# A recommendation tower in fp32: step 0's samples in one row of eight gathers, W1 in ten pieces, step 1's scratch ahead of step 0's diagonal

## Chip, cores, metric

One core of one Trainium2 chip. The time is device microseconds of one launch. The profile is one execution taken by the hardware profiler; its engines are PE (TensorE; PEld is its weight load), DVE (VectorE), ACT (ScalarE), POOL (GpSimd) and SP (SyncE, which here only issues DMAs).

## What is computed

512 samples have 39 ids each; each id picks a row of 16 numbers from one of 39 tables. Three cross layers follow, then a small dense network on the sums. Cut to what matters:

```python
e = stack([tbl_f[ids[:, f]] for f in range(39)], axis=1)      # 512 x 39 x 16
xk, outs = e, []
for W in (f0, f1, f2):                                        # 39*39, 128*39, 128*39 rows, 128 columns
    z = einsum('bfd,bgd->bfgd', e, xk).reshape(b, -1, 16)
    xk = einsum('bpd,pm->bmd', z, W)
    outs.append(xk)
z = concatenate(outs, axis=1).sum(-1)                         # 512 x 384
h = maximum(concatenate([z, dense_ctx], 1) @ W_top1 + b_top1, 0)
y = maximum(h @ W_top2 + b_top2, 0) @ W_top3                  # 512 x 1
```

## The kernel before

A **tile** is 8 samples times 16 dimensions, 128 columns. Three tiles make a **step**; there are 22 steps. Steps 0 and 1 are written out, then a loop runs pairs of steps.

Per step, the embedding rows come in by gathers on GpSimd (`gather`, 8 per step, each one sample of each of three tiles: 117 partitions, 16 numbers). They are written to a scratch in DRAM and read back in two forms (`to_scratch_and_back`: `x0_rep`, `x0_shifted`). VectorE multiplies these into seven chunks of pairs (`multiply_pairs`), TensorE sums them with W0 into x1 (`sum_pairs`), and x1 is split into a high and a low part. Each tile then has ten chunks (`y_chunk`, L953 to L955), each three matmuls of x1's parts with W1's parts; ScalarE or VectorE scale them by x0 and add them up (`multiply`, `accumulate`, on GpSimd `add`), in five banks that TensorE refills as they come free. The sum is x2. `make_s` (L965) multiplies x2 with `x0_diag`, the tile's embeddings laid out as a block diagonal, and the result S is kept for the last layer, which runs once at the end.

While step s runs its chunks, step s+1's pairs are made between them, at places that tables give: `AT_MULTIPLY...` (VectorE) and `AT_SUM...` (TensorE), counted as tile times ten plus chunk. `_FIRST` holds in step 0, `_SECOND` in step 1.

Step 0 has a start of its own. Its rows come by nine gathers (`FIRST_IDS`, three per tile; one sample is gathered twice), each tile's complete in turn. `expand_tile` (VectorE) puts a tile's rows at their places, `repeat_tile` and `shift_tile` (TensorE) make the two forms by matmuls with a matrix `spread` in place of the scratch, `multiply_tile` and `sum_tile_pairs` give x1, `round_tile` and `rest_of_tile` split it. Tiles 1 and 2 do this between tile 0's and tile 1's chunks, at places that `TILE_...` tables give. W1 is loaded in six pieces of 832 columns; ScalarE rounds them (`round_w1`), VectorE takes the rest (`rest_of_w1`), all six ahead of the chunks. W0 is loaded as two halves and added on VectorE (L863). 23 warm-up matmuls on the identity run on TensorE ahead of that (L1046).

Each engine runs its instructions in program order, and so do the DMAs of the SP queue: one that waits holds up all behind it. On SP the order is ids, identity, W0, spread, W1 (pieces 2 to 6 once the first three gathers are begun), step 0's diagonal (`diag`, eight DMAs, one per sample), scratch and reading back for step 1, step 1's diagonal, scratch and back for step 2, the layers' weights (`load_later`), and then diagonal and scratch in turn. `make_s` waits for all eight pieces of its step's diagonal; reading back (L409) waits until the step before has used all seven chunks of `x0_shifted`; step 1's waits in two parts, for `x0_rep` with the first three chunks and for the rest.

On GpSimd each step's eight ids are first copied to `rows_now` (`take_rows`, L467), so that the loop's gathers have one place to read from.

Of the kernel before, what the change touches and what calls it, by code (L numbers as in the profile page):

```python
# [34 lines left out]
P = 128  # L35
# [72 lines left out]
TILE_SUMS_ON_AT = {7: 1, 17: 2}  # L108

# [22 lines left out]
GATHERS_BEGUN = 4  # L132
GATHERS_AT = [(4, 5), (6,), (7,), (0,), (1, 2), (3,)]
# [11 lines left out]
def program(nc, ids, offsets, table, identity, spread, w0_upper, w0_lower, w1, w2, dense, wt1,  # L145
# [4 lines left out]
    with ctx:  # L150
# [62 lines left out]
        by_tile = S_flat[0:GF, 15 * BATCH:15 * BATCH + GROUPS * FIRST_COLS]  # L213
        first_gathered = S_flat[0:GF, 16 * BATCH:16 * BATCH + FIRST_IDS * DIM]
# [33 lines left out]
        ids_loaded, w0_loaded = sem("ids_loaded"), sem("w0_loaded")  # L248
# [5 lines left out]
        w1_loaded = [sem(f"w1_loaded{i}") for i in range(W1_PIECES)]  # L254
        mlp_loaded = sem("mlp_loaded")
        w2_loaded = [sem(f"w2_loaded{i}") for i in range(len(W2_LOADS) - 1)]
        rows_known = sem("rows_known")
# [3 lines left out]
        first_begun = sem("first_begun")  # L261
# [108 lines left out]
        def _(sp):  # L370
            sp.dma_start(ids_sb[:, :], ids).then_inc(ids_loaded, 16)
            sp.dma_start(identity_sb[:, :], identity).then_inc(identity_loaded, 16)
            sp.dma_start(w0_raw[0], w0_upper).then_inc(w0_loaded, 16)
            sp.dma_start(w0_raw[1], w0_lower).then_inc(w0_loaded, 16)
            sp.dma_start(spread_sb, spread).then_inc(spread_loaded, 16)
            cols = W1_COLS
            for i in range(W1_PIECES):
                if i == 1:

                    sp.wait_ge(first_begun, 1)  # L380
                sp.dma_start(w1_raw[:, i * cols:(i + 1) * cols],
                             w1[:, i * cols:(i + 1) * cols]).then_inc(w1_loaded[i], 16)
# [11 lines left out]
            def to_scratch_and_back(s, par, pair):  # L394
# [30 lines left out]
            def diag(s, par, pair):  # L425
# [6 lines left out]
                for b in range(SPT):  # L432
# [29 lines left out]
        def _(gp):  # L462
            def take_rows(s, par, pair):
# [5 lines left out]
                    rows_sb[:, bass.ds(s * SPT + FIRST_IDS - SPT, SPT)]).then_inc(rows_taken, 1)  # L469

            def gather(s, par, pair, which):

                gp.wait_ge(rows_taken, s)
# [19 lines left out]
            def step(s, par, pair):  # L493


                for t in range(tiles_of(s)):
                    for i, c in enumerate(c for c in range(Y_CHUNKS) if KIND[c] == ADD_G):
                        if i < 2:
                            at = t * 2 + i
                            if isinstance(s, int) and s < 2:  # L500
                                for of, which in FIRST_GATHERS_AT[s][at]:
                                    if which[0] == 0:
                                        take_rows(of, of % 2, of // 2)
# [8 lines left out]
                        if not is_first(s) or t > 0:  # L512
                            add(s, par, t, c)

            gp.wait_ge(ids_loaded, 32)
            nc.gpsimd.tensor_tensor(rows_sb[:, :], ids_sb[:, :],
                                    offsets_sb[:, :].to_broadcast(
                                        [GF, FIRST_IDS + (STEPS - 1) * SPT]),
                                    ALU.add).then_inc(rows_known, 1)
            gp.wait_ge(rows_known, 1)  # L520
            for r in range(FIRST_IDS):
                nc.gpsimd.indirect_dma_start(
                    out=first_gathered[:, r * DIM:(r + 1) * DIM], out_offset=None, in_=table,
                    in_offset=bass.IndirectOffsetOnAxis(ap=rows_sb[:, r:r + 1], axis=0),
                ).then_inc(first_done[r // FIRST_GATHERS], 16)
                if r == FIRST_GATHERS - 1:
                    gp.sem_inc(first_begun, 1)
# [11 lines left out]
        def _(act):  # L539
# [64 lines left out]
            def step(s, par, pair):  # L604
                if not is_first(s):
                    act.wait_ge(rows_copied, tile_parts(s))
                for t in range(tiles_of(s)):
                    if is_first(s):
                        act.wait_ge(rows_copied, t + 1)
                    for c in range(Y_CHUNKS):  # L610
# [3 lines left out]
                        if is_first(s):  # L614
                            if at in TILE_ROWS_AT:
# [23 lines left out]
            round_w1(0)  # L639
            copy_rep(0)  # L640
            act.wait_ge(ones_set, 1)
            copy_tile_rows(0)
            round_w1(1)
            round_tile(0)
            for i in range(2, W1_PIECES):
# [562 lines left out]
```

## Time and profile before

| | us |
|---|---|
| median of 3 runs (lowest, highest) | 653.21 (653.12, 654.15) |
| the profiled execution | 651.11 |
| its span, first to last instruction | 649.3 |
| TensorE busy | 634.2 (98%) |
| VectorE busy | 561.1 (86%) |
| ScalarE busy | 545.8 (84%) |
| GpSimd busy | 383.2 (59%) |
| granted TensorE clock, mean | 1.000 |

A row of the timeline gives start, duration, engine, line, operation, output <- inputs, and in brackets how long the engine was idle ahead of it and what ended that. Rows with a q behind the engine's name are its queue's, such as the issue of a DMA. A step in the loop takes about 26.7 us; steps 0 and 1 are done after some 83 us.

### The profile page before, as it was taken

How to read it: one execution, taken by the hardware profiler on the slowest of the kernel's cores; microseconds unless marked ns; L12 is line 12 of the kernel's file. 1: busy time of each engine (PE TensorE's matmuls, PEld its weight loads, DVE VectorE, ACT ScalarE, POOL GpSimd, SP SyncE). 2: the span in 40 equal slices, each digit the busy share in tenths (PEclk: the TensorE clock that was granted, in tenths of full speed). 3: DMA queues.
4: the chain of work that ended last, by engine and by line, in shares of the span. 5: the costliest groups of instructions: out<-in, count | busy, mean ns of one | idle time of the engine just before them, and what ended most of it. 6: DMA issues, size and time to landing. Idle time of an engine off the chain costs nothing.

```text
span 649.3 us, 13324 instructions
## 1 busy us (share of the span) xinstructions
PE 634.2 (98%) x2676; PEld 486.9 (75%) x2676; DVE 561.1 (86%) x1415; ACT 545.8 (84%) x1904; POOL 383.2 (59%) x340
## 2 busy tenths in 40 slices
PE   6989999999999999999999999999999999999998
PEld 6766767777777777777777777777777777787675
DVE  3877988988989889898899988989889889898994
ACT  2867788998988989889899898998989989899872
POOL 6755697565665656656568665666655666333430
PEclk9999999999999999999999999999999999999999
DMA  7036222022030330312302113022130221201200
GB/s 229 15 101 176 48 94 100 13 92 82 23 97 11 91 99 8 96 24 79 100 9 94 46 58 99 12 91 56 48 98 11 91 83 23 95 5 42 92 2 0
DMA packets 29834, 42.77 MB, mean 66 GB/s; under 512 B 16791, under 2 KB 25500, under 8 KB 27345
## 3 DMA queue, kind: packets, MB, share of 16 engines
q1 hardware_dynamic: 24019, 41.18, 19.6%
q0 software_dynamic: 5664, 1.36, 2.2%
q8 instruction: 7, 0.11, 0.1%
q14 instruction: 14, 0.11, 0.1%
q10 hardware_dynamic: 130, 0.00, 0.0%
HBM read 39.24 MB, written 1.91 MB: 63 GB/s over the span
## 4 chain that ended last, share of the span: by engine, by line
PE 86%; issue 4%; POOL 4%; DVE 3%; ACT 2%; DMA 1%; POOLq 0%; DVEq 0%; ACTq 0%
PE y_ps L953 21%; PE y_ps L954 20%; PE y_ps L955 20%; PE x_ps L939 13%; PE s_ps L965 5%; POOL acc_g L490 2%; POOL gathered L480 1%; PE y_ps L1090 1%; ACT prod L598 1%; PE y_ps L1092 1%; PE y_ps L1091 1%; DMA S<-in_table,rows_sb 1%; PE y_ps L1097 1%; PE x_ps L1038 1%; DVE s_lo L891 1%
## 5 line engine op out<-in xcount | busy, mean ns | idle before, releaser
L598 ACT ACTIVATE prod<-y_ps,x_rows 128x128 f32<-128x128 f32 x1216 | 339.7, 396 | 49.3 <-PE y_ps L955 40.9
L953 PE MATMUL y_ps<-w_hi,x_hi 128*128 128x512 f32 (+1 forms) x640 | 308.7, 482 | 2.1 <-DVE acc_v L781 1.2
L490 POOL TENSOR_TENSOR acc_g<-acc_g,prod 128x512 f32<-128x512 f32 x126 | 171.8, 1363 | 167.7 <-ACT prod L598 166.4
L954 PE MATMUL y_ps<-w_lo,x_hi 128*128 128x512 f32 (+1 forms) x640 | 249.5, 390 | 0.0
L955 PE MATMUL y_ps<-w_hi,x_lo 128*128 128x512 f32 (+1 forms) x640 | 249.1, 389 | 0.0
L781 DVE SCALAR_TENSOR_TENSOR acc_v<-y_ps,x_rows,acc_v 128x128 f32<-128x128 f32 x768 | 215.2, 342 | 3.2 <-PE y_ps L955 0.7
L480 POOL DMA_INDIRECT gathered<-in_table,rows_now x168 | 183.4, 1092 | 55.2 <-issue 38.4
L788 DVE TENSOR_TENSOR acc_v<-acc_v,prod 128x512 f32<-128x512 f32 (+1 forms) x192 | 135.6, 706 | 52.2 <-ACT prod L598 51.5
L953 PEld LDWEIGHTS y_ps<-w_hi,x_hi 128*128 128x128 f32 x640 | 120.4, 188 | 45.4 <-DVE acc_v L781 2.1
L954 PEld LDWEIGHTS y_ps<-w_lo,x_hi 128*128 128x128 f32 x640 | 120.7, 189 | 39.8
L955 PEld LDWEIGHTS y_ps<-w_hi,x_lo 128*128 128x128 f32 x640 | 120.2, 188 | 25.6
L939 PE MATMUL x_ps<-pairs,w 117*128 117x384 f32 (+1 forms) x294 | 116.4, 476 | 2.5 <-DVE pairs L707 2.1
L707 DVE TENSOR_TENSOR pairs<-x_rep,x_shifted 117x384 f32<-117x384 f32 (+1 forms) x147 | 89.6, 611 | 1.9 <-DMA x_shifted<-x_scratch 1.9
L598 ACT ACTIVATE acc_v<-y_ps,x_rows 128x128 f32<-128x128 f32 x256 | 73.6, 382 | 8.2 <-PE y_ps L955 7.8
L598 ACT ACTIVATE acc_g<-y_ps,x_rows 128x128 f32<-128x128 f32 x256 | 74.5, 398 | 0.6
L939 PEld LDWEIGHTS x_ps<-pairs,w 117*128 117x128 f32 x294 | 54.8, 189 | 15.0 <-issue 3.6
L803 DVE TENSOR_TENSOR acc_v<-acc_v,acc_g 128x512 f32<-128x512 f32 x64 | 44.0, 688 | 8.0 <-POOL acc_g L490 3.3
L965 PE MATMUL s_ps<-x_diag,x 128*128 128x320 f32 x128 | 45.0, 433 | 0.3 <-DVE x L816 0.3
L577 ACT ACTIVATE S<-s_ps 128x320 f32 (+1 forms) x64 | 29.2, 456 | 12.1 <-PE s_ps L965 10.0
L891 DVE TENSOR_TENSOR s_lo<-S,s_hi 128x512 fp32r<-128x512 f32 x33 | 28.8, 943 | 1.0 <-ACT s_hi L668 1.0
L965 PEld LDWEIGHTS s_ps<-x_diag,x 128*128 128x128 f32 x128 | 24.1, 189 | 7.1 <-DVE x L816 1.2
L809 DVE TENSOR_TENSOR acc_v<-acc_v 128x256 f32<-128x256 f32 x64 | 26.5, 414 | 0.0
(119 smaller groups left out, 311.2 us busy)
## 6 DMA issues: line engine op xcount, KB each, us to landing
x_shifted<-x_scratch SPq DMA_DIRECT2D x20, 1228.5 KB
x_rep<-x_scratch SPq DMA_DIRECT2D x21, 175.5 KB
x_diag<-x_rows SPq DMA_DIRECT2D x176, 7.5 KB
gathered<-in_table,rows_now POOLq DMA_INDIRECT x168
S<-in_w SPq DMA_DIRECT2D x6, 416.0 KB, 8.2
w_raw<-in_w SPq DMA_DIRECT2D x1, 1344.0 KB, 7.1
x_scratch<-gathered SPq DMA_DIRECT2D x21, 58.5 KB
wt_sb<-in_wt SPq DMA_DIRECT2D x1, 768.0 KB
```

The lines of the kernel that those rows point to most:

```text
L480: nc.gpsimd.indirect_dma_start(out=gathered[:, par, r * DIM:(r + 1) * DIM], out_offset=None, in_=table, in_offset=bass.IndirectOffsetOnAxi ...
L490: nc.gpsimd.tensor_tensor(acc_g[:, tp, 0:width], acc_g[:, tp, 0:width], prod[:, SLOT[c], 0:width], ALU.add).then_inc(g_op, 1)
L598: last = nc.scalar.activation(into[:, i * CROSS:(i + 1) * CROSS], y_bank(c)[:, i * CROSS:(i + 1) * CROSS], ACT.Copy, scale=x0_rows[:, par, ...
L707: nc.vector.tensor_tensor(pairs[0:rows, buf, 0:width], x0_rep[0:rows, 0:width], shifted, ALU.mult).then_inc(pairs_ready, 1)
L781: nc.vector.scalar_tensor_tensor(lane, y_bank(c)[:, i * CROSS:(i + 1) * CROSS], x0_rows[:, par, t, f:f + 1], lane, ALU.mult, ALU.add).then ...
L788: nc.vector.tensor_tensor(acc_v[:, tp, lanes], acc_v[:, tp, lanes], prod[:, SLOT[c], lanes], ALU.add).then_inc(v_op, 1)
L803: nc.vector.tensor_tensor(acc_v[:, tp, :], acc_v[:, tp, :], acc_g[:, tp, :], ALU.add).then_inc(folded, 1)
L939: mm(out, w0[0:rows, w], pairs[0:rows, buf, 0:width], start=first, stop=final).then_inc(pairs_used, 1)
L953: mm(y, hi, w1_hi[:, w], start=True, stop=False)
L954: mm(y, hi, w1_lo[:, w], start=False, stop=False)
L955: mm(y, lo, w1_hi[:, w], start=False, stop=True).then_inc(y_for_vector if KIND[c] == MULT_V else y_for_scalar, 1)
L965: mm(s_ps[:, 0:SPT * FCOLS], x2[:, tp, :], x0_diag[:, par, t, :], start=True, stop=True).then_inc(s_made, 1)
```

## The change

Step 0's ids are laid out anew: 24 samples in eight columns of three, so eight gathers do, of which tiles 0, 1 and 2 need the first 3, 6 and 8 (`FIRST_PARTS`). The first eight columns of ids come by a DMA of their own and are added to the offsets first; the other 168 are added behind the third gather. Steps 1 and 2 gather straight from `rows_sb`, without `take_rows`. W1 is loaded in ten pieces of one chunk (512 columns, the last 384), all after tile 0's gathers have landed; five are rounded ahead of the chunks, five between tile 0's. On SP, W0 stands behind spread, step 1's scratch is written ahead of step 0's diagonal, three pieces of that stand between writing and reading back, five behind; `load_later` moves from behind step 2's reading back to behind step 3's. The places of the pair products and sums in steps 0 and 1 change, four warm-up matmuls go, and on VectorE W0's sum stands behind `expand_tile(0)`.

```diff
-W1_PIECES = 6
-W1_COLS = FIELDS * CROSS // W1_PIECES
+W1_BEGUN = 5
-FIRST_GATHERS = -(-SPT // GROUPS)
-FIRST_COLS = FIRST_GATHERS * GROUPS * DIM
-FIRST_IDS = GROUPS * FIRST_GATHERS
-WARM_UP = 23
+FIRST_PARTS = [0, 3, 6, SPT]
+FIRST_COLS = GROUPS * DIM
+WARM_UP = 19
...
-AT_MULTIPLY_FIRST = [20, 21, 22, 23, 24, 25, 26]
-AT_SUM_FIRST = [22, 23, 24, 25, 26, 27, 28]
-AT_MULTIPLY_SECOND = [5, 6, 8, 10, 12, 14, 17]
-AT_SUM_SECOND = [9, 11, 13, 15, 17, 20, 23]
+AT_MULTIPLY_FIRST = [18, 20, 21, 23, 24, 25, 26]
+AT_SUM_FIRST = [21, 22, 23, 24, 25, 27, 28]
+AT_MULTIPLY_SECOND = [7, 9, 11, 13, 15, 17, 19]
+AT_SUM_SECOND = [10, 13, 15, 17, 19, 21, 24]
...
+AT_EXPAND = 2
-TILE_PAIRS_AT = {3: 1, 13: 2}
-TILE_PAIRS_ON_AT = {4: 1, 14: 2}
+TILE_PAIRS_AT = {3: 1, 12: 2}
+TILE_PAIRS_ON_AT = {4: 1, 13: 2}
+TAKEN_FROM = 3
+FIRST_DIAG = 3
...
-            for i in range(W1_PIECES):
-                if i == 1:
-
-                    sp.wait_ge(first_begun, 1)
...
+            for i in range(Y_CHUNKS):
+                cols = w1_piece(i)
+                if i == 0:
+
+                    sp.wait_ge(first_done[0], FIRST_PARTS[1] * 16)
+                sp.dma_start(w1_raw[:, cols], w1[:, cols]).then_inc(w1_loaded[i], 16)
...
-            diag(0, 0, 0)
-            to_scratch_and_back(1, 1, 0)
+            to_scratch(1, 1, 0)
+            diag(0, 0, 0, range(FIRST_DIAG))
+            back(1, 1, 0)
+            diag(0, 0, 0, range(FIRST_DIAG, SPT))
             diag(1, 1, 0)
             to_scratch_and_back(2, 0, 1)
-            load_later()
             diag(2, 0, 1)
             to_scratch_and_back(3, 1, 1)
+            load_later()
...
-                                    if which[0] == 0:
+                                    if which[0] == 0 and of >= TAKEN_FROM:
                                         take_rows(of, of % 2, of // 2)
...
+            for t in range(GROUPS):
+                for r in range(FIRST_PARTS[t], FIRST_PARTS[t + 1]):
+                    nc.gpsimd.indirect_dma_start(
+                        out=first_gathered[:, r * DIM:(r + 1) * DIM], out_offset=None, in_=table,
+                        in_offset=bass.IndirectOffsetOnAxis(ap=rows_sb[:, r:r + 1], axis=0),
+                    ).then_inc(first_done[t], 16)
+                if t == 0:
+                    gp.wait_ge(ids_loaded, 16)
+                    nc.gpsimd.tensor_tensor(rows_sb[:, SPT:STEPS * SPT], ids_sb[:, SPT:STEPS * SPT],
...
```

What moves on the queues, as the programs have it. On SP, from W1 on (`S<-in_w` is W1; `x_rep` and `x_shifted` are the reading back), before:

```order
L381 DMA S<-in_w 128x832 x6
L434 DMA x_diag<-x_rows 16x3x40 x8
L404 DMA x_scratch<-gathered 117x128
L404 DMA x_scratch<-gathered 60x128
L413 DMA x_rep<-x_scratch 117x1x384
L422 DMA x_shifted<-x_scratch 117x1x1152
L422 DMA x_shifted<-x_scratch 117x1x1536
L434 DMA x_diag<-x_rows 16x3x40 x8
```

On SP at the same place, now:

```order
L388 DMA S<-in_w 128x512 x9
L388 DMA S<-in_w 128x384
L410 DMA x_scratch<-gathered 117x128
L410 DMA x_scratch<-gathered 60x128
L446 DMA x_diag<-x_rows 16x3x40 x3
L421 DMA x_rep<-x_scratch 117x1x384
L430 DMA x_shifted<-x_scratch 117x1x1152
L430 DMA x_shifted<-x_scratch 117x1x1536
L446 DMA x_diag<-x_rows 16x3x40 x13
```

Of the eight pieces of step 0's diagonal five now stand behind step 1's reading back, where the 13 are five of step 0 and eight of step 1. On SP at the layers' weights (`wt_sb`), before, from step 2's reading back on:

```order
L422 DMA x_shifted<-x_scratch 117x1x2688
L388 DMA wt_sb<-in_wt 128x1536
L388 DMA wt_sb<-in_wt 128x1024
L388 DMA wt_sb<-in_wt 128x2
L388 DMA bt_sb<-in_bt 128x4
```

And now, from step 2's diagonal to the weights, with step 3's reading back:

```order
L446 DMA x_diag<-x_rows 16x3x40 x8
L410 DMA x_scratch<-gathered 117x128
L410 DMA x_scratch<-gathered 60x128
L421 DMA x_rep<-x_scratch 117x1x384
L430 DMA x_shifted<-x_scratch 117x1x2688
L394 DMA wt_sb<-in_wt 128x1536
L394 DMA wt_sb<-in_wt 128x1024
```

The weights now follow step 3's `x_shifted` instead of step 2's. On GpSimd, from the first sum of ids and offsets to the first sums of products, before:

```order
L516 TENSOR_TENSOR rows_sb<-ids_sb,offsets_sb 117x177
L522 DMA S<-in_table,rows_sb 117x16 x9
L467 COPY rows_now<-rows_sb 117x8
L480 DMA gathered<-in_table,rows_now 117x16 x8
L467 COPY rows_now<-rows_sb 117x8
L480 DMA gathered<-in_table,rows_now 117x16 x4
L490 TENSOR_TENSOR acc_g<-acc_g,prod 128x512
```

On GpSimd there, now:

```order
L534 TENSOR_TENSOR rows_sb<-ids_sb,offsets_sb 117x8
L540 DMA S<-in_table,rows_sb 117x16 x3
L546 TENSOR_TENSOR rows_sb<-ids_sb,offsets_sb 117x168
L540 DMA S<-in_table,rows_sb 117x16 x5
L498 DMA gathered<-in_table,rows_sb 117x16 x12
L508 TENSOR_TENSOR acc_g<-acc_g,prod 128x512
```

One gather and two copies are gone, and the sum of the other 168 columns stands between the third gather and the fourth.

## Rows read from the trace of the kernel before

**Rows 1.** Stretch: length, busy us (instructions) PE, PEld, DVE, ACT, POOL; clock; DMA share, GB/s

```profile
100.00:200.00 100.00, 100.00 (x418) 77.34 (x417) 88.88 (x240) 89.68 (x324) 65.57 (x58) 1.00 0.22 66
```

**Rows 2.** Chain of waits in order of time, the third gather: start, us, what

```profile
6.75 5.63 DMA S<-in_table,rows_sb
```

**Rows 3.** Timeline of PE, start to 90 us: rows behind idle time, and tile 0's S

```profile
12.94 0.45 PE L1018 MATMUL y_ps<-S 117*117 117x128 f32 x2 [2.05 <-DVE S L716]
...
36.39 0.91 PE L1038 MATMUL x_ps<-pairs,w 117*128 117x128 f32 x6 [1.12 <-DVE pairs L729]
...
40.24 0.70 PE L965 MATMUL s_ps<-x_diag,x 128*128 128x320 f32 x2
...
44.32 0.88 PE L939 MATMUL x_ps<-pairs,w 117*128 117x384 f32 x2 [0.76 <-DVE pairs L707]
...
63.74 0.88 PE L939 MATMUL x_ps<-pairs,w 117*128 117x384 f32 x2 [1.30 <-DVE pairs L707]
...
66.41 0.91 PE L939 MATMUL x_ps<-pairs,w 117*128 117x384 f32 x2 [0.39 <-issue]
...
89.85 0.50 PE L953 MATMUL y_ps<-w_hi,x_hi 128*128 128x512 f32 x1 [0.97 <-DVE acc_v L781]
```

**Rows 4.** Weight loads by line: ns min/median/max, first and last start; warm-up, then tile 0

```profile
L1046 PEld LDWEIGHTS y_ps<-identity_sb x27: 269/318/319, 3.3 to 8.4; 117*117 117x117 f32 x27
...
L1046 PEld LDWEIGHTS y_ps<-identity_sb x20: 182/183/319, 8.4 to 10.5; 117*117 117x117 f32 x20
...
L1018 PEld LDWEIGHTS y_ps<-S x2: 177/178/180, 12.9 to 13.0; 117*117 117x117 f32 x2
```

**Rows 5.** Timeline of POOL: ids, last gather of step 0, step 1's gathers, a later one

```profile
3.19 0.48 POOL L516 TENSOR_TENSOR rows_sb<-ids_sb,offsets_sb 117x177 int32<-117x177 int32 x1 [2.75 <-DMA ids_sb<-in_ids]
...
14.90 1.00 POOL L522 DMA_INDIRECT S<-in_table,rows_sb  x1 [0.30 <-issue]
15.90 0.20 POOL L467 COPY rows_now<-rows_sb 117x8 int32<-117x8 int32 x1
16.98 1.01 POOL L480 DMA_INDIRECT gathered<-in_table,rows_now  x1 [0.87 <-POOL rows_now L467]
...
27.46 1.08 POOL L480 DMA_INDIRECT gathered<-in_table,rows_now  x1 [0.30 <-issue]
...
75.65 1.00 POOL L480 DMA_INDIRECT gathered<-in_table,rows_now  x1 [0.30 <-issue]
```

**Rows 6.** Timeline of SP, 25 to 82 us: issues of diagonal, scratch, reading back, weights

```profile
25.31 5.22 SPq L434 DMA_DIRECT2D x_diag<-x_rows  x8
30.66 0.89 SPq L404 DMA_DIRECT2D x_scratch<-gathered  x2
32.74 0.95 SPq L413 DMA_DIRECT2D x_rep<-x_scratch  x1
33.75 1.65 SPq L422 DMA_DIRECT2D x_shifted<-x_scratch  x2
...
53.49 0.83 SPq L422 DMA_DIRECT2D x_shifted<-x_scratch  x1
54.37 1.47 SPq L388 DMA_DIRECT2D wt_sb<-in_wt  x3
...
77.93 0.73 SPq L404 DMA_DIRECT2D x_scratch<-gathered  x2
...
81.72 0.84 SPq L422 DMA_DIRECT2D x_shifted<-x_scratch  x1
```

**Rows 7.** Half microseconds as in the first group, where the DMA share falls

```profile
40.00:40.50 0.50, 0.50 (x3) 0.38 (x2) 0.00 (x0) 0.50 (x3) 0.11 (x2) 1.00 0.51 140
...
88.00:88.50 0.50, 0.50 (x4) 0.38 (x2) 0.44 (x1) 0.50 (x4) 0.36 (x1) 1.00 0.11 30
```

**Rows 8.** Timeline of DVE: first pair products of steps 2 and 3

```profile
63.02 0.57 DVE L707 TENSOR_TENSOR pairs<-x_rep,x_shifted 117x384 f32<-117x384 f32 x1 [1.93 <-DMA x_shifted<-x_scratch]
...
90.04 0.55 DVE L707 TENSOR_TENSOR pairs<-x_rep,x_shifted 117x384 f32<-117x384 f32 x1
```

More of the change, by code:

```diff
@@ L253, in program @@
         rep_ready = sem("rep_ready")
-        w1_loaded = [sem(f"w1_loaded{i}") for i in range(W1_PIECES)]
+        w1_loaded = [sem(f"w1_loaded{i}") for i in range(Y_CHUNKS)]
         mlp_loaded = sem("mlp_loaded")
         w2_loaded = [sem(f"w2_loaded{i}") for i in range(len(W2_LOADS) - 1)]
-        rows_known = sem("rows_known")
+        first_rows_known, rows_known = sem("first_rows_known"), sem("rows_known")
         rows_taken = sem("rows_taken")
@@ L405, in to_scratch_and_back, with back @@
                         scratch_written[par], 16)
+            def back(s, par, pair):
                 sp.wait_ge(scratch_written[par], writes_to(par, pair))
@@ L423, in to_scratch_and_back, with diag @@
                         x0_first_loaded if first and begin == 0 else x0_loaded, 16)
-            def diag(s, par, pair):
+            def to_scratch_and_back(s, par, pair):
+                to_scratch(s, par, pair)
+                back(s, par, pair)
+            def diag(s, par, pair, samples=range(SPT)):
                 sp.wait_ge(rows_copied, tile_parts(s))
@@ L431, in diag @@
                 sp.sem_inc(sp_waits_over, 1)
-                for b in range(SPT):
+                for b in samples:
                     rows = slice(b * DIM, (b + 1) * DIM)
@@ L468, in take_rows @@
                     rows_now[:, par, :],
-                    rows_sb[:, bass.ds(s * SPT + FIRST_IDS - SPT, SPT)]).then_inc(rows_taken, 1)
+                    rows_sb[:, bass.ds(s * SPT, SPT)]).then_inc(rows_taken, 1)
             def gather(s, par, pair, which):
-                gp.wait_ge(rows_taken, s)
+                begun = isinstance(s, int) and s < TAKEN_FROM
+                if not begun:
+                    gp.wait_ge(rows_taken, s - TAKEN_FROM + 1)
                 wait(gp, transposed, s - 2)
@@ L513, in step @@
                             add(s, par, t, c)
[L515 to L519, printed above, removed]
-            gp.wait_ge(rows_known, 1)
[L521 to L527, printed above, removed]
+            gp.wait_ge(first_ids_loaded, 32)
+            nc.gpsimd.tensor_tensor(rows_sb[:, 0:SPT], ids_sb[:, 0:SPT],
+                                    offsets_sb[:, :].to_broadcast([GF, SPT]),
+                                    ALU.add).then_inc(first_rows_known, 1)
+            gp.wait_ge(first_rows_known, 1)
+            for t in range(GROUPS):
[7 more added lines that the diff above has]
+                    nc.gpsimd.tensor_tensor(rows_sb[:, SPT:STEPS * SPT], ids_sb[:, SPT:STEPS * SPT],
+                                            offsets_sb[:, :].to_broadcast([GF, (STEPS - 1) * SPT]),
+                                            ALU.add).then_inc(rows_known, 1)
+            gp.wait_ge(rows_known, 1)
             run_steps(gp, step, 2)
@@ L642, in _ @@
             copy_tile_rows(0)
+            round_w1(0)
             round_w1(1)
             round_tile(0)
-            for i in range(2, W1_PIECES):
+            for i in range(2, W1_BEGUN):
                 round_w1(i)
@@ L819, in rest_of_w1 @@
             def rest_of_w1(i):
[L820 removed]
+                cols = w1_piece(i)
                 dve.wait_ge(w1_hi_ready, i + 1)
@@ L873, in _ @@
             expand_tile(1)
-            for i in range(3, W1_PIECES):
+            for i in range(3, W1_BEGUN):
                 rest_of_w1(i)
-            expand_tile(2)
             run_steps(dve, step)
```

66 lines of the change are left out of this document (36 added, 30 removed).

## The prediction, made before the changed kernel was run

> **What bounds the kernel now.** I read the busy table by stretches first: from 100 us on TensorE is busy without a gap [rows 1], so every microsecond by which its work starts earlier or waits less ahead of that is a microsecond of the end, and nothing after it can be gained. Then I listed TensorE's own idle time in its timeline [rows 3]. Ahead of the full stretch stand 2.05 us after the warm-up, 1.12 us at 36.39 (tile 2's pair products), 0.76 us at 44.32 (the first pair product of step 1), 1.30 and 0.39 us at 63.74 and 66.41 (the first ones of step 2), and 0.97 us at 89.85 (VectorE, which was itself late). The chain of waits gives the start its cause: the third gather of tile 0 is begun at 6.75 and lands 5.63 us later, at 12.38 [rows 2]. What feeds the later gaps is the SP queue, read last: diagonal at 25.31, scratch at 30.66, reading back at 32.74 [rows 6].
>
> All times below are those of the profiled execution, which took 651.11 us with a span of 649.3; the median of the runs is 653.21. I work out a difference in the trace and subtract it from the median.
>
> **The start.** Tile 0 still needs three gathers, so what gets shorter is what lies around them. The sum of ids and offsets takes 0.48 us for 177 columns [rows 5]; for 8 I take 0.2, the price of the copy of 8 columns at 15.90, and 0.3 for the smaller list's landing (it could be 0): the third gather begins 0.6 earlier, at 6.15. It landed after 5.63 us while W1 was loading; now W1 waits for it. A gather begun at 75.65 was on its way to scratch at 77.93, 2.28 us later [rows 5, 6]. So tile 0 is there between 8.4 and 11.8, and I take 8.9, near the quiet row, since only W0 and the spread matrix are still under way. TensorE can't use all of that: of the 46 warm-up records 27 are at 318 ns a weight load, until 8.4 us, and the rest at 183 [rows 4]. The granted clock reads 1.00 in [rows 1]; these loads tell the level, 1.2 GHz and then 2.4. The warm-up ends at 10.89 (12.94 less 2.05), so the later 20 records take 0.125 us each; four matmuls fewer are eight records, 1.0 us, and tile 0's matmuls begin at about 9.9 or 10.0 and not at 12.94: 2.9 us earlier. The rounding of W1 in ten pieces, five of them between chunks, moves work that was queued ahead of the chunks to places between them, on ScalarE and VectorE; the columns are the same, the fixed cost of four more instructions on each is a few tenths. I cost it at nothing because of the next part: there are some 3 us in which both wait for TensorE. Without that cover it would cost up to 1 us, if the first two pieces land after tile 0's sums.
>
> **The gap at 36.39.** Tile 2's first pair product stands one place earlier on VectorE and no longer behind a sum that waits for ScalarE: 1.12 us less. TensorE would then come to the product S of tile 0, at 40.24 before [rows 3], at 40.24 - 2.9 - 1.1 = 36.2.
>
> **The diagonal, which takes its place.** That product needs all eight diagonal pieces of step 0. Before, they were issued from 25.31 to 30.53, nearly 10 us ahead of use. Now five of the eight stand behind the scratch of step 1 and its reading back, and scratch waits for step 1's gathers. On GpSimd these start at 16.98 - 1.30 (the ninth gather) - 1.08 (copying the list and the wait behind it, 15.90 to 16.98) - 0.6 (above) + 0.8 (the second sum, 0.48, and its 0.3 of issue) = 14.8. First to last start took 27.46 - 16.98 = 10.48, so the last begins at 25.3 and lands 2.3 to 3.2 later (the second from 27.46 to 30.66, at most, as SP was busy until then): 28.0. On SP follow the two writes, 0.89, and three diagonal pieces at 5.22 / 8 = 0.65: 31.0, which covers the 2.08 from write to reading back (30.66 to 32.74). The reading back is 2.66 of issue (32.74 to 35.40): 33.7. Five pieces, 3.26: the last is begun at 36.3 and issued at 37.0. Alone it would land some 1.6 us after its begin, as scratch's second write did (begun near 31.1, read back from 32.74): 37.9. But x_shifted is being moved just then: before, the engines' share fell at 40.0 to 40.5, 7.5 us after x_rep's issue [rows 7], which now gives 31.0 + 7.5 = 38.5, and pieces issued behind come after that. I take 39.0. The bounds are 37.5 (gathers in 2.28, landing alone) and 41.9 (step 1's gathers take 5.63 as tile 0's did, 3 us more). So TensorE waits from 36.2 to 39.0, 2.8 us, and of the 4.0 gained so far 40.24 - 39.0 = **1.2 us** stays (from 2.7 to -1.7).
>
> **Behind it.** The first pair product of step 1 stands two chunks earlier; the 0.76 at 44.32 goes but for 0.1, since the second one now follows tile 1's merge as the first did: **0.7**. The twelve loads of the layers' weights moved from behind step 2's reading back to behind step 3's. Before, x_shifted of step 2, issued at 53.49 with the weights at 54.37 right behind, landed at 63.0, 9.5 us later; that of step 3, issued at 81.72 with nothing behind, was moved by 88.0 to 88.5, 6.5 later [rows 6 to 8]. So step 2's data come 3 us earlier, against a wait of 1.93 on VectorE, and its products and sums were moved a chunk or two back besides: 1.30 + 0.39 = **1.7** goes. In step 3 the 3 us come back: VectorE used the data at 90.04, 1.8 after they were there, and will be there up to 1 us sooner, so it waits 1.2 to 2.2. TensorE needs the first product only five chunks later, so it loses less: between 0 and the 1.7 that a wait of 1.93 cost in step 2. I take **-1.0**, nearer to that row than to none. The gap at 89.85 came from GpSimd's sum, late behind gathers; step 1's sums of pairs are spread further back, which gives GpSimd two more of them, 1.3 us, of time: **1.0** goes (0 to 1.0).
>
> Sum: 1.2 + 0.7 + 1.7 - 1.0 + 1.0 = 3.6 us, 653.2 - 3.6 = **649.6**.
>
> **A rule against it.** TensorE's longest idle time between matmuls, 2.05 us, left its clock alone: the weight loads after it are 178 ns [rows 4]. The new wait is longer, about 2.8 us. The Trainium skill, TensorE: Matmul & The Clock Gate, section Why this matters for your kernels, says to leave no gap of more than about 3 us between bursts, since the clock then returns to its lower level. No row before shows such a gap; by that rule the wait stands at the edge, and if it counts as too long the sum is the 652.1 below instead of 649.6.
>
> **The rivals.**
> - *The diagonal lands in time and the weights hurt nobody.* It lands at 37.5, for TensorE keeps 2.7, and the weights' -1.0 falls away: 2.7 + 0.7 + 1.7 + 1.0 = 6.1, 647.1. For it: a diagonal piece is 7.5 KB; against it: 1.2 MB are under way on the same queue. If TensorE doesn't wait there at all it is 4.0 + 3.4 = 7.4, 645.8, the least I can find.
> - *The gains are eaten.* The diagonal lands at 40.5 (-0.3), the weights cost 1.7 at step 3 and GpSimd stays late (0): -0.3 + 0.7 + 1.7 - 1.7 = 0.4, 652.8. The clock's fall gives nearly the same: at the start the lower level lasted from 3.3 to 8.4 us, so a second such stretch would lose half of 5.1, 2.5 us, of the 3.6: 652.1.
> - *Slower: the wait for the diagonal grows long.* If step 1's gathers take what tile 0's took (+3) and reading back takes the 9.5 us of step 2 (+2 on 7.5), it lands at 44: 3.8 later than TensorE came there before. With the 2.4 behind it that is 1.4 slower, and with the clock at the lower level after such a wait 3.9: 657.1. It decides from a landing at 42.6 on. Against it: by then W1 has long been loaded.
> - *The start isn't earlier,* since the third gather still takes 5.6 us. Then TensorE comes to the diagonal at about 39, doesn't wait, and the end is the forecast's all the same; only the trace tells them apart.
>
> **How the numbers follow.** Forecast, 2 to 5 us less (with the last rival, which ends there): 0.56. Diagonal in time: 0.20. Eaten, within 1.3 us either way: 0.16. Slower: 0.08. A measurement of this kernel tells about 0.2%, 1.3 us, from no change; so faster 0.76, same 0.16, slower 0.08. The range goes from 646.8, which leaves out the upper half of the second case, to 652.8, which takes in most of the third and leaves out the slower one.
>
> **What would show it.** Right: matmuls on tile 0 from about 10 us; an idle stretch of 2 to 3 us on TensorE just ahead of tile 0's S, ended by the diagonal; no idle time at the first pair products of steps 1 and 2; VectorE waiting for x_shifted in step 2 of the chunks, where step 3's products are made. Wrong: no idle time ahead of S (the SP queue or the landing is quicker than I think), weight loads above 300 ns behind it (the clock), or new idle time between the chunks of tile 0 (W1 too late).

## The result, and the profile after

The changed kernel takes 656.07 us, median of 8 runs (655.27 to 659.91), against 653.11 of the kernel before on the same chip (8 runs, 650.54 to 654.15): ratio 1.006, interval 1.004 to 1.008. It is slower by 0.6%, 3.0 us, where 3.6 us less was forecast. Its profiled execution took 655.99 us with a span of 654.2, 4.9 more than before's span; before's profiled execution (651.11) lay 2.0 us under its median, so the traces differ by more than the medians.

TensorE's timeline of the changed kernel (start, us, engine, line, operation; in brackets the idle time ahead and what ended it), with the rows that answer to [rows 3]:

```profile
10.04 0.39 PE L1046 MATMUL y_ps<-S 117*117 117x128 f32 x2
...
21.81 0.42 PE L1039 MATMUL x_ps<-S 117*128 117x39 f32 x2 [0.98 <-DVE S L741]
...
43.42 1.41 PE L993 MATMUL s_ps<-x_diag,x 128*128 128x320 f32 x2 [6.32 <-issue]
...
46.82 0.39 PE L981 MATMUL y_ps<-w_hi,x_hi 128*128 128x512 f32 x1
...
52.98 0.91 PE L967 MATMUL x_ps<-pairs,w 117*128 117x384 f32 x2 [1.29 <-DVE pairs L731]
...
58.36 0.91 PE L967 MATMUL x_ps<-pairs,w 117*128 117x384 f32 x2 [0.38 <-DVE pairs L731]
59.10 0.70 PE L993 MATMUL s_ps<-x_diag,x 128*128 128x320 f32 x2
...
95.02 0.91 PE L967 MATMUL x_ps<-pairs,w 117*128 117x384 f32 x2 [1.82 <-DVE pairs L731]
...
97.08 0.80 PE L993 MATMUL s_ps<-x_diag,x 128*128 128x320 f32 x2 [0.46 <-DVE x L841]
```

The start is 2.9 us earlier, as planned. Two rows more of the kernel before, on TensorE, for what follows:

```profile
41.99 0.40 PE L953 MATMUL y_ps<-w_hi,x_hi 128*128 128x512 f32 x1
...
53.33 0.70 PE L965 MATMUL s_ps<-x_diag,x 128*128 128x320 f32 x2
```

In the changed kernel TensorE sits idle for 6.32 us ahead of tile 0's S (L993), from 37.10 to 43.42; the same product began at 40.24 before, without waiting. The row names no releaser (`issue`). Of the two things that S needs, x2 was there by 35.6 (VectorE L841, begun at 34.28, 1.31 us long), which leaves the diagonal; in e3 below the row names it. The 1.12 at 36.39, the 1.30 and 0.39 of step 2 and the 0.97 at 89.85 [rows 3] are gone; 1.29 and 0.38 in tile 1 and 1.82 and 0.46 near 95 are new. The 0.98 at 21.81, between tile 0's chunks, is ended by the expanding of tile 2's rows, which stood on VectorE behind a piece of W1's rest (`w_lo`):

```profile
20.90 0.68 DVE L847 TENSOR_TENSOR w_lo<-S,w_hi 128x512 fp32r<-128x512 f32 x1
21.50 0.25 DVE L741 TENSOR_TENSOR S<-S 117x96 f32<-117x96 f32 x1
```

The SP queue of the changed kernel (issue time and length; `x_diag` is the diagonal), against [rows 6]:

```profile
29.08 0.75 SPq L410 DMA_DIRECT2D x_scratch<-gathered  x2
30.03 2.03 SPq L446 DMA_DIRECT2D x_diag<-x_rows  x3
32.18 0.94 SPq L421 DMA_DIRECT2D x_rep<-x_scratch  x1
33.17 1.64 SPq L430 DMA_DIRECT2D x_shifted<-x_scratch  x2
35.00 8.47 SPq L446 DMA_DIRECT2D x_diag<-x_rows  x13
...
84.52 0.83 SPq L430 DMA_DIRECT2D x_shifted<-x_scratch  x1
85.40 1.47 SPq L394 DMA_DIRECT2D wt_sb<-in_wt  x3
```

At 8.47 / 13 = 0.65 us each, the last of step 0's five late pieces is issued by 38.3. S starts 5.1 us after that. Half microseconds of the changed kernel, columns as in [rows 1]:

```profile
39.00:39.50 0.50, 0.00 (x0) 0.00 (x0) 0.08 (x1) 0.00 (x0) 0.50 (x1) 1.00 0.81 250
39.50:40.00 0.50, 0.00 (x0) 0.00 (x0) 0.50 (x1) 0.00 (x0) 0.32 (x2) 0.93 0.87 251
40.00:40.50 0.50, 0.00 (x0) 0.00 (x0) 0.01 (x1) 0.00 (x0) 0.50 (x1) 0.50 0.73 149
40.50:41.00 0.50, 0.00 (x0) 0.00 (x0) 0.00 (x0) 0.00 (x0) 0.40 (x1) 0.50 0.39 91
...
42.50:43.00 0.50, 0.00 (x0) 0.00 (x0) 0.00 (x0) 0.00 (x0) 0.00 (x0) 0.50 0.19 12
...
46.50:47.00 0.50, 0.50 (x3) 0.44 (x2) 0.26 (x1) 0.21 (x1) 0.00 (x0) 0.74 0.22 62
```

Two things are to be seen. The last two columns: some 250 GB/s until 40, most of it `x_shifted`, and from 41 on only a trickle (41 GB/s, falling to 12 at 42.5), in which the diagonal's last pieces must come in, since S starts at its end. And the clock (third from the end): 0.50, the lower of its two levels, from 39.9 until 46.8, so that S and the two chunks behind it (six matmuls) take 3.40 us (43.42 to 46.82) instead of 1.75 (40.24 to 41.99 before).

### The profile page after: what moved, and what is told of

Its sections match the earlier page's. It is cut to its first block, busy times and chain, and to the rows that moved or that the text cites. A ratio compares the mean times of both kernels' runs of the same rounds, so it can differ in the third digit from the quotient of the medians.

```text
span 654.2 us, 13335 instructions
## 1 busy us (share of the span) xinstructions
PE 635.0 (97%) x2668; PEld 487.4 (75%) x2668; DVE 562.6 (86%) x1419; ACT 546.3 (84%) x1908; POOL 379.1 (58%) x338
## 3 DMA queue, kind: packets, MB, share of 16 engines
HBM read 39.23 MB, written 1.91 MB: 63 GB/s over the span
## 4 chain that ended last, share of the span: by engine, by line
PE 87%; issue 4%; DVE 3%; DMA 3%; ACT 2%; POOL 2%; SPq 0%; DVEq 0%; POOLq 0%; ACTq 0%
PE y_ps L982 20%; PE y_ps L981 20%; PE y_ps L983 20%; PE x_ps L967 13%; PE s_ps L993 5%; DMA x_shifted<-x_scratch 1%; PE y_ps L1118 1%; PE y_ps L1120 1%; PE y_ps L1074 1%; PE y_ps L1119 1%; POOL acc_g L508 1%; POOL gathered L498 1%; ACT prod L620 1%; PE y_ps L1125 1%; PE x_ps L1066 1%
## 5 line engine op out<-in xcount | busy, mean ns | idle before, releaser
L498 POOL DMA_INDIRECT gathered<-in_table,rows_now x152 | 162.5, 1069 | 48.5 <-issue 28.7
L731 DVE TENSOR_TENSOR pairs<-x_rep,x_shifted 117x384 f32<-117x384 f32 (+1 forms) x147 | 88.1, 601 | 2.5 <-DMA x_shifted<-x_scratch 2.5
L993 PE MATMUL s_ps<-x_diag,x 128*128 128x320 f32 x128 | 45.8, 439 | 7.1 <-issue 6.3
L993 PEld LDWEIGHTS s_ps<-x_diag,x 128*128 128x128 f32 x128 | 24.2, 191 | 14.6 <-issue 7.6
```

Of the source, the lines that this page charges most:

```text
L498: nc.gpsimd.indirect_dma_start(out=gathered[:, par, r * DIM:(r + 1) * DIM], out_offset=None, in_=table, in_offset=bass.IndirectOffsetOnAxi ...
L731: nc.vector.tensor_tensor(pairs[0:rows, buf, 0:width], x0_rep[0:rows, 0:width], shifted, ALU.mult).then_inc(pairs_ready, 1)
L993: mm(s_ps[:, 0:SPT * FCOLS], x2[:, tp, :], x0_diag[:, par, t, :], start=True, stop=True).then_inc(s_made, 1)
```

## Experiments

All are variants of the two kernels. e1 to e4 shared runs of before with a median of 652.0, e5 to e8 of 652.23, e9 to e11 of 653.19, e12 of 654.34; ratios are against those.

**e1, all eight diagonal pieces ahead of scratch**, in the changed kernel:

```diff
-            to_scratch(1, 1, 0)
-            diag(0, 0, 0, range(FIRST_DIAG))
-            back(1, 1, 0)
-            diag(0, 0, 0, range(FIRST_DIAG, SPT))
+            diag(0, 0, 0)
+            to_scratch_and_back(1, 1, 0)
```

> The changed kernel with one part undone: all eight diagonal pieces of step 0 ahead of step 1's scratch, as before. Theory Q (queue: the product S of tile 0 waits for diagonal pieces that stand behind the reading back on SP): the 6.3 us of idle time ahead of S go, and with them the stretch at the lower clock, 1.65 us; SP has nothing to do from 13.4 to 29.1 us, so scratch isn't later. 656.1 - 6.3 - 1.7 = 648.1. Rival C (the chunks themselves, W1 in ten pieces or the new places of the pair products, cost the time): not below 653.

Measured: 649.82 us, ratio 0.996 (0.993 to 0.999). TensorE's timeline and, below it, the SP queue of e1:

```profile
37.08 0.70 PE L991 MATMUL s_ps<-x_diag,x 128*128 128x320 f32 x2
```

```profile
23.42 5.23 SPq L446 DMA_DIRECT2D x_diag<-x_rows  x8
29.31 0.75 SPq L410 DMA_DIRECT2D x_scratch<-gathered  x2
```

No idle time is left ahead of S, and scratch is written at 29.31, as in the changed kernel (29.08): the eight issues ran while SP had nothing else to do, so the split bought scratch nothing. That one move is worth some 6 us, and turns the change into a gain. Theory Q had expected 648.1; where the other 1.7 us are isn't traced. In the profiled execution the clock falls once, at 91.1, in the second of two waits at step 3 (1.37 and 0.95 us, as e5 shows them below), but the six runs with a clock of 1.000 have a median of 649.28 too.

**e2, the split alone**, in the kernel before: the same four lines put in, nothing else.

> The kernel before with only this part of the change: step 1's scratch ahead of step 0's diagonal, three pieces between, five behind the reading back. Theory Q: the last piece lands 5 us after its issue, at about 44.8, TensorE comes there at 40.2 and waits 4.6 us, loses 1 to 1.7 more at the lower clock, and gets 0.8 back at the pair product behind it: 658.5. Rival C: no difference, 653.

Measured: 658.66 us, ratio 1.010 (1.007 to 1.014).

```profile
45.41 1.36 PE L974 MATMUL s_ps<-x_diag,x 128*128 128x320 f32 x2 [4.95 <-issue]
```

TensorE's timeline of e2 has the wait ahead of S, 4.95 us, with none of the rest of the change. So the order on SP is enough by itself to make the kernel slower. That 658.5 was hit is in part luck: its sum had no term for step 3, where e2 waits 1.97 us at 97.02 and the clock falls a second time.

**e3, matmuls on the identity in the wait**, ahead of tile 0's S in the changed kernel, so that the clock has no reason to fall:

```diff
+                if isinstance(n, int) and n == 0:
+                    pe.wait_ge(first_pairs, GROUPS * 2 - 1)
+                    for _ in range(29):
+                        mm(s_ps[0:GF, 0:GF], identity_sb[:, :], identity_sb[:, :], start=True,
+                           stop=True)
```

> The changed kernel with 29 matmuls on the identity put into TensorE's wait ahead of tile 0's S. The wait should end at the same 43.4 us; if the clock fell for want of work in it, weight loads behind it are at 190 ns and not above 300, and 1.65 us come back: 654.4. If the clock has nothing to do with it: 656.1.

Measured: 655.65 us, ratio 1.006 (1.004 to 1.008). Inconclusive on the price. In the profiled execution scratch was 1.3 us later than in the changed kernel, so the matmuls ended 2.24 us too early, and the clock fell all the same, after S had begun. TensorE's timeline of e3, then its half microseconds:

```profile
36.96 6.11 PE L993 MATMUL s_ps<-identity_sb 117*117 117x117 f32 x58
45.30 0.81 PE L999 MATMUL s_ps<-x_diag,x 128*128 128x320 f32 x2 [2.24 <-DMA x_diag<-x_rows]
```

```profile
45.50:46.00 0.50, 0.50 (x3) 0.34 (x3) 0.00 (x0) 0.00 (x0) 0.00 (x0) 0.98 0.10 15
46.00:46.50 0.50, 0.50 (x3) 0.50 (x2) 0.00 (x0) 0.35 (x1) 0.00 (x0) 0.50 0.10 15
```

The row at 45.30 does settle one thing: here the profile names the diagonal (`x_diag`) as what ended the wait.

**e4 and e7, less of the reading back ahead of the five pieces.** In the changed kernel, e4 issues the second part of step 1's `x_shifted` (0.7 MB) behind them, e7 both parts (1.2 MB), so that only `x_rep` stands ahead. For e7, with the three DMAs of the reading back numbered (0 is `x_rep`); e4 has (0, 1) ahead and (2,) behind:

```diff
-            back(1, 1, 0)
+            back(1, 1, 0, (0,))
             diag(0, 0, 0, range(FIRST_DIAG, SPT))
+            back(1, 1, 0, (1, 2))
```

> The changed kernel with the second part of step 1's reading back (702 of 1404 KB) behind the last five diagonal pieces instead of ahead. If these wait for the bytes ahead of them on the queue, they land when half of the bytes are there and 0.8 us of issue is saved: at about 40.3 instead of 43.4, idle time 3.4 us, 656.1 - 3.1 - 1 = 652. If the pieces themselves are slow to land (5 us from the last issue, whatever stands ahead): 0.8 us, 655.3.

> The changed kernel with both parts of step 1's x_shifted behind the five late diagonal pieces, so that of the reading back only x_rep (0.2 MB written, three copies) stands ahead of them. Theory Q (the diagonal is late because its last five pieces follow the 1.2 MB of x_shifted on SP's queue, in issue and in landing): the fifth piece is issued by about 36.6, lands 2 us later at 38 to 39, TensorE waits 1 to 2.5 us ahead of S, too short for the clock to fall. x_shifted comes 3.3 us later and the first pair products of step 1 wait for it by 0 to 2 us: 650.5 to 652.5. Rival (a small piece takes over 3 us to land whatever is ahead of it): S starts at 41 or later with over 4 us of idle time and the clock falls again: 653.5 to 656.

Measured: e4 653.87 us, ratio 1.000 (0.998 to 1.003); e7 651.73 us, ratio 0.998 (0.995 to 1.001). The five issues on SP and TensorE's S, e4 first, then e7:

```profile
35.60 3.25 SPq L451 DMA_DIRECT2D x_diag<-x_rows  x5
```

```profile
42.13 1.40 PE L999 MATMUL s_ps<-x_diag,x 128*128 128x320 f32 x2 [5.17 <-issue]
```

```profile
34.29 3.17 SPq L451 DMA_DIRECT2D x_diag<-x_rows  x5
```

```profile
38.76 0.78 PE L999 MATMUL s_ps<-x_diag,x 128*128 128x320 f32 x2 [2.01 <-issue]
43.68 0.88 PE L973 MATMUL x_ps<-pairs,w 117*128 117x384 f32 x2 [2.23 <-DVE pairs L737]
```

e4 lies between its two expectations (652 and 655.3): scratch was written at 30.26, 1.2 us later than in the changed kernel, and S starts 1.3 us earlier. From the end of the fifth issue to S it is 42.13 - 38.85 = 3.3 us with half of `x_shifted` ahead, 38.76 - 37.46 = 1.3 with none, and 5.1 with all of it in the changed kernel. A piece that small is quick with no `x_shifted` ahead of it, and it is late because of what is ahead. Whether by the order of the queue or because the DMA engines are busy with `x_shifted` isn't separated: no run issued the pieces on another engine's queue. Against before e7 is no gain, since its `x_shifted` is then late for the first pair product of step 1 (2.23), and the clock falls after those two waits, 1.0 us behind the second.

**e5 and e6, the layers' weights elsewhere**, both on top of e1. e5 issues them between step 2's diagonal and step 3's scratch, e6 at their place of before:

```diff
             to_scratch_and_back(2, 0, 1)
+            load_later()                # e6
             diag(2, 0, 1)
+            load_later()                # e5
             to_scratch_and_back(3, 1, 1)
-            load_later()
```

> All eight diagonal pieces stand ahead of scratch, as in e1, and besides the layers' weights are issued between step 2's diagonal and step 3's scratch, where the SP queue of e1 stood idle. Theory L (small waits late in the start come from the weights, which follow a reading back on the same queue and share its engines): VectorE no longer waits for x_shifted near 87 us, TensorE's idle times of 1.37 and 0.95 us at 88.6 and 91.2 go, and with them the clock's fall to 0.50 until 94.5: 1.4 + 0.9 + half of 3.5 = some 3 to 4 us under e1, 646 to 647, at least 5 us under before. Rival C (the places of pair products and sums in the tables are too close, the weights matter little): TensorE still waits over 1 us there and the time stays within 1 us of e1, 649 to 650.5.

> e1 with the layers' weights back at their old place, right behind step 2's reading back. L: the wait moves to step 2's first pair product near 63 us, where VectorE waits about 2 us for x_shifted and TensorE up to 1.3 us, less what the later places of the products give; step 3's waits near 88 us go, and the clock doesn't fall there: 648 to 649.5, 0.5 to 2 us under e1. C: the wait near 88 us stays, and the one near 63 is added: 651 to 652.

Measured: e5 650.4 us, ratio 0.996 (0.993 to 0.998), no better than e1; e6 647.98 us, ratio 0.994 (0.991 to 0.996). TensorE's timeline of e5, and its half microseconds:

```profile
88.84 0.91 PE L965 MATMUL x_ps<-pairs,w 117*128 117x384 f32 x2 [1.37 <-DVE pairs L729]
...
91.42 1.43 PE L991 MATMUL s_ps<-x_diag,x 128*128 128x320 f32 x2 [0.97 <-DVE x L839]
```

```profile
90.50:91.00 0.50, 0.00 (x0) 0.00 (x0) 0.50 (x1) 0.00 (x0) 0.48 (x1) 1.00 0.02 3
91.00:91.50 0.50, 0.09 (x1) 0.09 (x1) 0.50 (x2) 0.00 (x0) 0.33 (x1) 0.61 0.00 0
...
94.00:94.50 0.50, 0.50 (x3) 0.37 (x2) 0.50 (x3) 0.50 (x3) 0.00 (x0) 0.50 0.10 15
```

Step 3's wait stayed as it was in e1 (1.37 and 0.95). Ahead of the scratch, the weights delay step 3's gathers instead: the last one starts at 72.36 and scratch follows at 77.09, 4.7 us later, where e6 has 72.86 and 75.58, 2.7 us. In e6 TensorE has no idle time in step 3, and 0.61 us in step 2. So moving the weights to step 3 comes out as a loss of some 1.8 us in the medians (e1's 649.82 against e6's 647.98), where the prediction had a gain of 0.7 (1.7 less 1.0). The two intervals overlap; among the runs with a clock of 1.000 the medians are 649.28 and 647.3. That the weights' traffic is what slows e5's gathers is read from their standing side by side.

**e11, the weights alone undone** in the changed kernel, the split kept.

> The changed kernel with one thing undone: the layers' weights behind step 2's reading back as before the change. Theory L2 (the weights' move costs 1.8 us net, as e6 against e1 has it): 653.5 to 655, no wait for x_shifted at 94 us, and a wait of 0 to 1.5 us at step 2's first pair product near 68 us. Rival (in the changed kernel the diagonal's wait has delayed everything by 6 us, so the weights no longer matter): 655.5 to 656.5.

Measured: 656.87 us, ratio 1.008 (1.005 to 1.011), above both expectations. The trace did what was expected: no wait near 95, 0.53 us at step 2, span 652.9 against 654.2, though its profiled execution was the fastest of the six. But the clock, after the wait for the diagonal, lay at 0.50 from 38.9 to 49.1, 10.2 us instead of 6.8, and the six runs had mean clocks of 0.989 to 0.995. By its median the undoing gained nothing, so what the weights cost in the changed kernel is not shown; e6 against e1 speaks for a loss, as said, with intervals that overlap.

**e8, e9 and e10, the tables.** e8 is e5 with the four `AT_..._FIRST` and `_SECOND` tables of before; e9 is e6 with the two `_FIRST` ones of before; e10 is e6 with all four, so that of the change only the start is left.

> e5 with the four tables of the places of pair products and sums in steps 0 and 1 as they were before the change. If the new places cause the idle time of 1.28 us at the fourth pair product (46.1 in e1; 52.98 in the changed kernel), it goes or shrinks under 0.5, the 0.76 of before at the first pair product comes back, and VectorE's waits for x_shifted of steps 2 and 3 make up for it: within 1 us of e5. If the new places are worth what the prediction gave them (0.7 at step 1 and most of 1.7 at step 2), e8 is 1 to 2.5 us slower than e5.

> All diagonal pieces ahead of scratch, the weights at their old place (both as in e6), and besides the two tables of step 0 as before the change; those of step 1 stay new. Theory T (the new places in step 0 only exchange one wait for another: in e6 1.67 us at the first pair product, 1.28 at the fourth and 0.40 at the sixth, while e8, with old places, had 1.31 at the first and 0.15 in all behind it): step 1's first chunk comes 1.5 to 2 us earlier than in e6, step 2's and 3's data don't come earlier by as much, so 0.5 to 1.5 us of it stays: 646.5 to 647.5 against e6's 648.0. Rival G (GpSimd's gathers pace what follows, so whatever is won ahead of them is waited for at step 3): 648 to 649, with VectorE waiting over 1 us for x_shifted near 86 us.

> Of the change only the start: eight gathers, W1 in ten pieces, no copies of the lists for steps 1 and 2; the order of the SP queue and all four tables as before. By the prediction's terms this is 2.9 us of start and 1.1 us of the gap at 36.39, 4.0 us less than before, without the 0.7, 1.7 and 1.0 of the tables. Theory T: 648 to 649.5, step 2's waits of 1.3 and 0.4 us back or nearly. Rival G: the gathers are the pace, and a start 2.9 us earlier is given back: 650.5 to 652.

Measured: e8 650.08 us, ratio 0.996 (0.993 to 0.998), the same as e5. e9 646.8 us, ratio 0.990 (0.987 to 0.993), under e6's 0.994. e10 651.11 us, ratio 0.997 (0.996 to 0.999). In e8 to e10 the 1.28 us at the fourth pair product, which e1, e5 and e6 have as the changed kernel has it, is gone; the first product waits 1.1 to 1.3 us, and all behind it in tile 1 and 2 only 0.15. So step 0's new places lose about 1 us (e6 to e9; the two intervals overlap), where the prediction had a gain of 0.7. Step 1's new places, beside weights at their old place, gain 4.3 us in the medians (e10 to e9), or 3.5 among the runs with a clock of 1.000 (648.7 to 645.2), more than the 1.7 and 1.0 given. The start alone, e10, brings 2.1 us, in the range of rival G. That the gathers are the pace is not shown by it: e9 gains 3.5 to 4.3 us more with the same gathers, by two tables alone. TensorE's timeline of e10 shows where a start 2.8 us earlier goes without them:

```profile
60.38 0.88 PE L965 MATMUL x_ps<-pairs,w 117*128 117x384 f32 x2 [0.76 <-DVE pairs L729]
62.98 0.91 PE L965 MATMUL x_ps<-pairs,w 117*128 117x384 f32 x2 [0.31 <-issue]
...
86.41 0.50 PE L979 MATMUL y_ps<-w_hi,x_hi 128*128 128x512 f32 x1 [0.97 <-DVE acc_v L804]
89.87 0.80 PE L991 MATMUL s_ps<-x_diag,x 128*128 128x320 f32 x2 [1.06 <-DVE x L839]
```

e9's profiled execution, the slowest of its six (649.7), still waited for step 2's data. Its VectorE, then its SP queue:

```profile
60.39 2.24 DVE L729 TENSOR_TENSOR pairs<-x_rep,x_shifted 117x384 f32<-117x384 f32 x1 [1.67 <-DMA x_shifted<-x_scratch]
```

```profile
50.17 0.84 SPq L430 DMA_DIRECT2D x_shifted<-x_scratch  x1
51.05 1.55 SPq L394 DMA_DIRECT2D wt_sb<-in_wt  x3
```

**e12, the weights behind the last step's diagonal**, on top of e9.

```diff
             to_scratch_and_back(2, 0, 1)
-            load_later()
             diag(2, 0, 1)
...
             diag(STEPS - 1, 1, STEPS // 2 - 1)
+            load_later()
```

> e9 with one move: the twelve loads of the layers' weights behind the last step's diagonal, near 577 us, where SP has nothing else and some 20 us are left before their first use. Theory W (it is the weights' traffic that delays whatever reads back or gathers beside it, wherever they stand among steps 1 to 3): x_shifted of steps 2 and 3 is moved within 7.5 us of its issue, VectorE's wait of 1.67 us and TensorE's idle 2.97 us of e9 at step 2's first pair products go, and with them the clock's fall at 64 us: 1.5 to 3 us under e9, 644 to 645.5, some 8 us under before. Rival G (the gathers on GpSimd are the pace): the same microseconds are waited for at step 3, 646.5 to 648.

Measured: 644.5 us, ratio 0.988 (0.984 to 0.991), 1.2% under before and 1.8% under the changed kernel's 656.07. Half microseconds of e12 behind step 2's reading back, whose `x_shifted` it issues at 50.20:

```profile
55.50:56.00 0.50, 0.50 (x4) 0.41 (x3) 0.15 (x1) 0.50 (x4) 0.00 (x0) 1.00 0.69 268
56.00:56.50 0.50, 0.50 (x3) 0.39 (x3) 0.50 (x2) 0.50 (x4) 0.00 (x0) 1.00 0.22 76
```

What waited longest on TensorE in the first 100 us of e12 (waiter, releaser: us in total, times, longest):

```profile
PE y_ps L1072 <- DMA identity_sb<-in_identity: 3.1, 1, 3.1
PE x_ps L965 <- DVE pairs L729: 1.1, 1, 1.1
PE x_ps L1037 <- DVE S L739: 0.8, 1, 0.8
```

`x_shifted` is through by 56.3, 6.1 us after its issue; in e9, with the weights right behind, it is waited for until 60.39, 10.2 us after. In e12 no wait of steps 2 and 3 is left and the clock doesn't fall, as theory W has it. How much the move brings is less sure: 2.3 us in the medians, some 1.6 by the ratios, whose intervals overlap (0.987 to 0.993 for e9), and 0.7 among runs with a clock of 1.000 (645.2 to 644.5).

## Why the prediction was wrong, step by step

It came out as the rival that had 0.08: a long wait for the diagonal, with the clock's fall behind it, 657.1 against 656.07 measured, and from a landing at 42.6 on; it was 43.4. The direction is that rival's, and the diagonal as its cause; that the sum comes so near is luck. Its landing was made of gathers 3 us longer and a reading back 2 us longer, and it kept 2.4 us of gains behind and gave 2.5 to the clock. In the trace gathers and reading back are some 1 us longer each, the pieces take 2 us more, behind it 0.5 us is lost, and the clock takes 1.65.

- **The start: right.** Third gather begun at 6.30 (6.15 was given), tile 0's matmuls at 10.04 ("about 9.9 or 10.0"), first chunk 2.96 us earlier. Of the gap at 36.39, 1.12 went and 0.98 at 21.81 came, so TensorE was at S at 37.10 and not 36.2. The 0.98 comes from W1's rest between the chunks, which VectorE had ahead of tile 2's rows. The term was put at nothing for some 3 us in which both engines wait; VectorE had no such wait just there. It didn't move the end, as TensorE then had to wait for the diagonal.
- **The diagonal: the step that failed, "I take 39.0".** The queue ran 1.1 us later than worked out: the last gather started at 25.43 (25.3 given), scratch followed 3.65 us later, at 29.08 and not 28.0, and the fifth late piece was issued by 38.3 and not 37.0. That was inside the bounds. What was not: I let the pieces land half a microsecond after `x_shifted`, which I had done at 38.5. In the trace `x_shifted` is through between 40.5 and 41.0, as the falling rate has it, and the five pieces take another 2.4 to 2.9 us from there. e4 has the same: its first half is through by some 39.5 (88 GB/s in the half microsecond from 39.0, 42 in the next), S starts at 42.13, 2.6 later. So of the 4.4 us from 39.0 to 43.4, 1.1 are the queue, 0.9 to 1.4 a reading back that took 8.3 to 8.8 us from `x_rep`'s issue where 7.5 was taken, and 1.9 to 2.4 the landing behind it. The 1.6 us of "landing alone", counted from the fifth piece's begin, was nearly right where no `x_shifted` is ahead (1.9 in e7). The upper bound of 41.9 let only the gathers grow, not the landing.
- **Why behind means late.** The issue times and S in e4, e7 and the changed kernel show pieces that wait for what is ahead of them. The Trainium skill, DMA: Bandwidth & Descriptors, section Queues, rings and completion order, gives a reason that fits: on each DMA engine descriptors are consumed in ring order, and a semaphore's increment lands only after every earlier write of that engine. By that a piece of 7.5 KB can't be known to be there before what stands ahead of it on the DMA engines that carry it. Why the five take 2.4 to 2.9 us more behind it stays open.
- **The clock: named, but kept out of the sum.** It fell 2.8 us into the idle time, and cost 3.40 - 1.75 = 1.65 us after S; the rival had 2.5.
- **Behind it.** The 0.76 at 44.32 went, as given, but 1.29 and 0.38 came for it: the forecast looked at the first products of a step and not at the fourth and sixth. Step 2's 1.30 + 0.39 went, as given (1.7). The 0.97 at 89.85 went, as given. The weights' -1.0 was -2.3 (1.82 and 0.46 near 95); the bound of 1.7 was too near, because behind VectorE's wait of 1.91 a second operation, x2's last sum, came late too and took 1.37 us. That undoing the move gives this back in the changed kernel e11 doesn't show.

In the trace the terms add up. TensorE reaches S 3.14 us earlier, waits 6.32: 3.2 late. The clock 1.65 and tile 1's products 0.9 (1.29 + 0.38 - 0.76) make it 5.8 late at tile 1's S (59.10 against 53.33). Step 2 gives back 1.7 and step 3 takes 1.3 (1.82 + 0.46 - 0.97): 5.4; the span is 4.9 longer, and the rest is waits of 0.25 and less. Of the 8.5 us between forecast and measurement in the spans (4.9 and -3.6), the diagonal's landing is 4.4, the clock 1.65, tile 1's products 1.6, the weights 1.3, which is 9.0; smaller waits gave back 0.5.

## To carry to other kernels

A small DMA that somebody waits for belongs ahead of a large one on its queue, and its landing is counted from the end of what is ahead of it, not from its issue (here 2.4 to 2.9 us from there). Before a transfer is moved, look whether the queue stood idle where it was: the eight diagonal issues cost nothing at 23.4 to 28.7 us (e1). Data not needed until the end are loaded where nothing reads back or gathers beside them, and not merely behind a later step; and a long wait on TensorE is priced with the clock in it, 1.65 us here.

## What the runs showed of the hardware

The granted clock's fall is not tied to one length of wait. It fell 2.8 us into the idle 6.32 of the changed kernel and 2.0 us into the idle 6.27 of e11, but in e4 and e2 it held for as long as TensorE was idle, 5.17 and 4.95 us, and fell as S began. Half microseconds of e11 and then of e4, whose S begins at 43.17 and 42.13:

```profile
38.50:39.00 0.50, 0.00 (x0) 0.00 (x0) 0.15 (x1) 0.00 (x0) 0.50 (x1) 0.85 0.93 255
```

```profile
41.50:42.00 0.50, 0.00 (x0) 0.00 (x0) 0.00 (x0) 0.00 (x0) 0.50 (x1) 1.00 0.82 332
42.00:42.50 0.50, 0.36 (x1) 0.40 (x2) 0.00 (x0) 0.00 (x0) 0.46 (x1) 0.62 0.91 347
```

It fell 0.7 us behind the idle 2.24 of e3, and in e5 0.7 us into an idle 0.97, with 1.6 us of work between that and an idle 1.37; yet it held through 2.05 us of idle time at the start of before [rows 3, 4], and through 1.67 and 1.28 in e6, with 4.5 us of work between. The Trainium skill, TensorE: Matmul & The Clock Gate, section Why this matters for your kernels, warns of gaps of more than about 3 us; the falls in or right behind the waits of 4.95 to 6.32 us agree, e3 and e5 show that shorter ones, or two together, can do it too. The clock lay low for 3.4 us (e5, 91.1 to 94.5), 6.8 (the changed kernel) or 10.2 (e11).

The falls go with much of the spread of the times. Of 35 runs of the kernel before in one set, the 11 with a mean clock of 1.000 have a median of 650.9 us, the 13 with 0.997 one of 652.1, the 5 with 0.995 one of 655.2 and the 5 with 0.992 one of 656.3, without a change in the code; the last, with 0.990, took 657.56. How much of that the clock takes, and how much the waits ahead of its falls, isn't separated. A change that takes the short waits out of the first 100 us can gain a second time, by the runs in which the clock no longer falls: e12's six runs, all at 1.000, lie at 643.8 to 644.7 but for one, 647.31.

Last, VectorE's last sum of x2 (128x128) took 1.83 us in e1 and e5, where GpSimd's add (89.70 to 90.98 in e5) ran beside it; it is the operation that TensorE then waited for (0.95 and 0.97 us). In e6 the sum took 0.28 us (from 88.59), though an add ran beside it there as well (87.91 to 90.48); that add took 2.57 us instead of 1.28. That the two engines got in each other's way, now at the cost of the one and now of the other, is read from the overlap alone, and wasn't tried.
